# Reciprocal spread as pairs of 64-row matmuls, two argument banks and a new TensorE order in a two-layer interaction kernel

## The diff under test

The spread splits each 128-row matmul group into two of 64 rows: j = 0 on rows 0 to 63 into one bank, j = 1 on rows 64 to 127 into another. To allow it, the strips of the sums are permuted (`sum_tile`), and `psB` has two banks. The argument chunks have two banks in turn where they had three by a table. The k sum of the first layer is four matmuls of 32 columns by 50 instead of one of 128 by 200, and its copy goes from ScalarE to VectorE. TensorE's order is rewritten. For tiles before the first one, GpSimd makes the next arguments ahead of weighting, and ScalarE exponentiates earlier. The read-back of z is cut by fields into five pieces for all four blocks, not for the first alone.

```diff
+ARG_BANKS = 2
-MISC = 6
+MISC = 5
+JK = J // 4
+def starts(t):
+    return isinstance(t, int) and t < 0
+def sum_tile(ul):
+    return 2 * (ul % 2) + ul // 2
-        psA = pb("psA", [P, 3, 512])
+        psA = pb("psA", [P, ARG_BANKS, 512])
-        psB = pb("psB", [P, 512])
+        psB = pb("psB", [P, 2, 512])
...
             def store_ks(T):
-                sp.dma_start(out[bass.ds(T * BT, BT), 0:J], ks[:]).then_inc(ks_stored, 16)
+                for j in range(4):
+                    sp.dma_start(out[bass.ds(T * BT, BT), JK * j:JK * (j + 1)], ks[32 * j:32 * j + BT]).then_inc(ks_stored, 16)
...
-                bank = ARG_BANK[c]
-                if pos(n * CHUNKS + c - ARG_BACK[c] + 1):
-                    pe.wait_ge(exp_done, n * CHUNKS + c - ARG_BACK[c] + 1)
+                bank = c % ARG_BANKS
+                if pos(n * CHUNKS + c - ARG_BANKS + 1):
+                    pe.wait_ge(exp_done, n * CHUNKS + c - ARG_BANKS + 1)
...
             def sums(t, h, e):
-                        mm = nc.tensor.matmul(psS[32 * ul:32 * ul + 32, 0:G], ...
+                        mm = nc.tensor.matmul(psS[32 * sum_tile(ul):32 * sum_tile(ul) + 32, 0:G], ...
...
             def spread(t, h, p):
                     for j in range(2):
-                        mm = nc.tensor.matmul(psB[:, j * G:(j + 1) * G], bck[:, h, 2 * p + j, :], r_part[:, n, :],
-                                              start=n == 0 and j == 0, stop=n == 2, skip_group_check=True)
+                        rows = slice(64 * j, 64 * j + 64)
+                        mm = nc.tensor.matmul(psB[:, j, 0:G], bck[rows, h, 2 * p + j, :], r_part[rows, n, :],
+                                              start=n == 0, stop=n == 2)
...
             def l0_transpose(T, j):
-                if pos(MISC * T + j - 1):
-                    pe.wait_ge(misc_used, MISC * T + j - 1)
+                if pos(MISC * T + (0, 0, 1, 2)[j]):
+                    pe.wait_ge(misc_used, MISC * T + (0, 0, 1, 2)[j])
...
-            def l0_ksum(T):
-                pe.wait_ge(misc_used, MISC * T + 5)
-                nc.tensor.matmul(psM[:, 1, 0:J], ones_k[:], o0[:], start=True, stop=True).then_inc(misc_done, 1)
+            def l0_ksum(T, t):
+                pe.wait_ge(misc_used, MISC * (T + 1))
+                for j in range(4):
+                    mm = nc.tensor.matmul(psS[32 * j:32 * j + 32, G:G + JK], ones_k[:, 0:32], o0[:, JK * j:JK * (j + 1)],
+                                          start=True, stop=True, skip_group_check=True)
+                mm.then_inc(ks_done, 1)
...
         # TensorE's body, second part of last_chunks
-                        chunks(7)
-                        l0_product(T, 9, 11)
                         spread(t - 1, 1, 1)
-                        chunks(8)
-                        l0_product(T, 11, NCH0)
-                        chunks(9)
+                        chunks(7)
+                        product(9, 11)
+                        chunks(8, 9)
+                        product(11, NCH0)
...
         # h == 0, new order
+                        chunks(0, 1)
+                        sums(t - 1, 1, ...)
+                        chunks(2, 3)
+                        ksum(t - 2, 1, ...)
+                        chunks(4)
+                        l0_transpose(T, 0); l0_transpose(T, 1)
+                        chunks(5)
+                        spread(t - 1, 0, 0)
+                        chunks(6)
+                        l0_transpose(T, 2); l0_transpose(T, 3)
+                        chunks(7)
+                        product(0, 2)
+                        chunks(8)
+                        product(2, 4)
+                        spread(t - 1, 0, 1)
+                        chunks(9)
+                        product(4, 6)
         # h == 1, new order
+                        chunks(0)
+                        l0_ksum(t + 2, t)
+                        sums(t, 0, ...)
+                        chunks(1, 2)
+                        ksum(t - 1, 0, ...)
+                        chunks(3)
+                        spread(t - 1, 1, 0)
+                        chunks(4)
+                        product(6, 8)
+                        chunks(5)
+                        product(8, 9)
+                        chunks(6)
...
         # ScalarE's body
-                    if h == 1 and live(t + 4):
+                    if h == (0 if starts(t) else 1) and live(t + 4):
                         exp0(t + 4, s)
...
         # GpSimd's body
+                if starts(t) and live(t + 5):
+                    args0(t + 5, 1 - s)
                 if live(t + 4):
                     weight0(t + 4, s)
...
-                if live(t + 5):
+                if live(t + 5) and not starts(t):
                     args0(t + 5, 1 - s)
...
             for n in range(1, B // P):
-                load_z(n)
+                for k in (0, 1, 2, 3, 4):
+                    load_z(n, k)
...
-                pe.wait_ge(z_loaded[n % 2], 32 * BT * ((n - 1) // 2 + 1))
```

More of the change, by code:

```diff
@@ L29 @@
 CHUNKS = FA * 2
-ARG_BANK = [0, 1, 2, 1, 0, 2, 1, 0, 1, 2]
-ARG_BACK = [3, 3, 3, 2, 4, 3, 3, 3, 2, 4]
+ARG_BANKS = 2
 Q_STEPS, Q_DIFFS, Q_CASTS = 2, 3, 4
-MISC = 6
+MISC = 5
+JK = J // 4
 Z_DMAS = 8
@@ L97, in cin_kernel @@
         zS = sb("zS", [P, 2, 2 * G])
-        ks = sb("ks", [BT, J])
+        ks = sb("ks", [P, JK])
         s0 = sb("s0", [P, 2, 3, F])
@@ L168, in cin_kernel @@
         q_casts = sem("q_casts")
+        ks_done = sem("ks_done")
+        ks_copied = sem("ks_copied")
         ks_stored = sem("ks_stored")
-        z_loaded = [sem(f"z_loaded{n}") for n in range(2)]
-        z_piece = [sem(f"z_piece{k}") for k in range(len(Z_PIECES))]
+        z_piece = [[sem(f"z_piece{n}_{k}") for k in range(len(Z_PIECES))] for n in range(2)]
         z_added = sem("z_added")
@@ L261, in store_ks @@
             def store_ks(T):
-                sp.wait_ge(misc_used, MISC * (T + 1))
-                sp.dma_start(out[bass.ds(T * BT, BT), 0:J], ks[:]).then_inc(ks_stored, 16)
+                sp.wait_ge(ks_copied, T + 1)
+                for j in range(4):
+                    sp.dma_start(out[bass.ds(T * BT, BT), JK * j:JK * (j + 1)], ks[32 * j:32 * j + BT]).then_inc(ks_stored, 16)
             def body(t, s):
@@ L274, in body @@
                     read_q(t + 1, 1 - s)
-                if live(t + 2):
-                    store_ks(t + 2)
+                if live(t + 1):
+                    store_ks(t + 1)
                 if live(t - 2):
@@ L287, in _, with load_z @@
             zb = E[:].rearrange("p (n s) a g -> p n (s a g)", n=2)
[L289 to L296, removed]
+            def load_z(n, k):
                 lo, hi = Z_PIECES[k]
@@ L299, in load_first @@
                     rows = slice(32 * b, 32 * (b + 1))
-                    dst = zb[rows, 0, lo * G:hi * G] if lo < F else arg0[rows, 0]
-                    sp.dma_start(dst.rearrange("p (f g) -> p f g", g=G), z_dram[0:32, lo:hi, b]).then_inc(z_piece[k], 16)
+                    dst = zb[rows, n % 2, lo * G:hi * G] if lo < F else arg0[rows, n % 2]
+                    sp.dma_start(dst.rearrange("p (f g) -> p f g", g=G), z_dram[32 * n:32 * (n + 1), lo:hi, b]).then_inc(z_piece[n % 2][k], 16)
             def between(t):
@@ L314, in between @@
                         sp.wait_ge(z_stored[s], 16 * Z_DMAS * (TILES // 2 - 2))
-                    load_first(0)
-                    load_first(1)
+                    load_z(0, 0)
+                    load_z(0, 1)
                     sp.wait_ge(v_built, TILES)
@@ L322, in between @@
                     for k in range(2, len(Z_PIECES)):
-                        load_first(k)
+                        load_z(0, k)
             tiles_of(sp, body, between)
-            sp.wait_ge(ks_stored, 16 * TILES)
+            sp.wait_ge(ks_stored, 64 * TILES)
             for n in range(1, B // P):
@@ L370, in sums @@
                     for ul in range(GU):
-                        mm = nc.tensor.matmul(psS[32 * ul:32 * ul + 32, 0:G], ones_f[:, h], E[:, e, fa, ul * G:(ul + 1) * G],
+                        mm = nc.tensor.matmul(psS[32 * sum_tile(ul):32 * sum_tile(ul) + 32, 0:G], ones_f[:, h], E[:, e, fa, ul * G:(ul + 1) * G],
                                               start=h == 0 and fa == 0, stop=h == 1 and fa == FA - 1, skip_group_check=True)
@@ L427, in l0_product @@
                     mm.then_inc(misc_done, 1)
-            def l0_ksum(T):
-                pe.wait_ge(misc_used, MISC * T + 5)
-                nc.tensor.matmul(psM[:, 1, 0:J], ones_k[:], o0[:], start=True, stop=True).then_inc(misc_done, 1)
+            def l0_ksum(T, t):
+                pe.wait_ge(misc_used, MISC * (T + 1))
+                if pos(T):
+                    pe.wait_ge(ks_copied, T)
+                if pos(t):
+                    pe.wait_ge(part_step, 4 * t)
+                for j in range(4):
+                    mm = nc.tensor.matmul(psS[32 * j:32 * j + 32, G:G + JK], ones_k[:, 0:32], o0[:, JK * j:JK * (j + 1)],
```

(84 more changed lines are left out.)

## What the kernel has to compute

```python
# inputs (512, 40, 32); two layers, each with wq, wk, wv, cw (200 outputs)
for wq, wk, wv, cw in params:
    x0_wk = inputs * wk
    x0_wv = inputs * wv
    xi_wq = res * wq
    phi = jnp.einsum('bfk,bgk->bkfg', x0_wk, xi_wq)
    alpha = jax.nn.softmax(phi, axis=2)
    x = alpha * jnp.transpose(x0_wv, (0, 2, 1))[:, :, :, None]
    x = x.reshape(Bb, Kk, -1)
    out = jnp.einsum('bkc,cj->bjk', x, cw[0])
    outs.append(out)
    res = out
return jnp.concatenate(outs, axis=1).sum(axis=-1)
```

## The kernel as it stood

| what | value |
|---|---|
| time, median of 3 runs | 2764.55 us (2763.01 to 2765.64) |
| the profiled execution: time, span | 2765.25 us, 2763.4 us |
| TensorE matmuls busy | 2684.7 us (97%) |
| TensorE weight loads busy | 2207.6 us (80%) |
| GpSimd busy | 2103.2 us (76%) |
| VectorE busy | 2040.9 us (74%) |
| ScalarE busy | 1780.0 us (64%) |
| mean granted TensorE clock | 0.99 |

### One profiled run, no edit

How to read it: one execution, slowest core, us unless ns; L and a number is a source line. 1 busy time by engine, 2 the same in 40 slices (tenths; PEclk the granted TensorE clock), 3 DMA queues, 4 the chain that set the end, 5 groups by cost and what they waited for, 6 DMA issues and landing times.

```text
span 2763.4 us, 103507 instructions
## 1 busy us (share of the span) xinstructions
PE 2684.7 (97%) x34688; PEld 2207.6 (80%) x34688; DVE 2040.9 (74%) x2441; ACT 1780.0 (64%) x4225; POOL 2103.2 (76%) x1737
## 2 busy tenths in 40 slices
PE   4999999999999999999999999999999999999879
PEld 3788888888888888888888888888888888888579
DVE  3687777787777777787877787778777787877610
ACT  3666666666667666666666666667666666666422
POOL 7978788878888888878787888888888878786000
PEclk8999999999999999999999999999999999999989
DMA  3322222222222222222222222222222222223394
GB/s 131 108 58 50 62 48 63 49 58 53 57 55 55 55 57 55 55 56 53 60 48 63 49 60 50 57 55 55 55 57 55 55 56 54 58 49 100 91 196 78
DMA packets 417246, 178.17 MB, mean 64 GB/s; under 512 B 338992, under 2 KB 416304, under 8 KB 416432
## 3 DMA queue, kind: packets, MB, share of 16 engines
q1 hardware_dynamic: 417200, 177.54, 28.0%
HBM read 96.59 MB, written 80.77 MB: 64 GB/s over the span
## 4 chain that ended last, share of the span: by engine, by line
PE 95%; DVE 2%; POOL 1%; SPq 1%; issue 1%; DMA 1%; ACT 0%; POOLq 0%; DVEq 0%
PE psM L425 21%; PE psS L371 17%; PE psA L355 17%; PE psZ L398 12%; PE psB L383 10%; PE psM L417 8%; PE psZ L403 3%; PE psA L444 3%; PE psM L431 2%; PE psM L459 1%; DVE E L845 1%; DMA arg<-z_dram 1%; POOL arg L733 0%; SPq L293 0%; POOL arg L705 0%
## 5 line engine op out<-in xcount | busy, mean ns | idle before, releaser
L580 ACT ACTIVATE E<-psA 128x400 f32<-128x400 f32 x2560 | 1166.6, 510 | 766.6 <-PE psA L355 764.8
L845 DVE TENSOR_TENSOR E<-E,psB 128x2000 f32<-128x2000 f32 x512 | 1138.9, 2224 | 315.8 <-PE psB L383 304.7
L425 PE MATMUL psM<-cw_sb,y0T 124*128 124x200 f32 (+1 forms) x3328 | 740.8, 343 | 0.0
L355 PE MATMUL psA<-q_st,a_diag 128*128 128x200 bf16 x5120 | 708.1, 251 | 3.2 <-ACT E L580 3.0
L355 PEld LDWEIGHTS psA<-q_st,a_diag 128*128 128x128 bf16 x5120 | 494.9, 119 | 106.9 <-issue 40.9
L425 PEld LDWEIGHTS psM<-cw_sb,y0T 124*128 124x128 f32 (+1 forms) x3328 | 532.4, 191 | 17.2 <-ACT y0T L591 0.3
L371 PE MATMUL psS<-E,ones_f 128*32 128x200 f32 x10240 | 488.5, 335 | 0.8 <-ACT E L580 0.8
L735 POOL TENSOR_TENSOR arg<-arg,s 128x1600 f32<-128x1600 f32 x128 | 465.6, 3637 | 10.0
L733 POOL TENSOR_TENSOR arg<-arg,rec 128x1600 f32<-128x1600 f32 x128 | 368.9, 2882 | 105.5 <-DVE rec L810 105.5
L371 PEld LDWEIGHTS psS<-E,ones_f 128*32 128x32 f32 x10240 | 305.5, 109 | 121.2 <-ACT E L580 1.3
L398 PE MATMUL psZ<-E,v_st 128*32 128x200 f32 x8192 | 393.3, 332 | 0.0
(11 more groups left out here) (47 smaller groups left out, 2228.9 us busy)
## 6 DMA issues: line engine op xcount, KB each, us to landing
q_st<-q_parts SPq DMA_DIRECT2D x256, 200.0 KB, 3.6
a_diag<-a_parts SPq DMA_DIRECT2D x2048, 3.8 KB
q_parts<-q_out SPq DMA_DIRECT2D x128, 250.0 KB, 2.0
q_parts<-q_out SPq DMA_DIRECT2D x128, 100.0 KB, 2.0
z_dram<-zS SPq DMA_DIRECT2D x512, 25.0 KB, 2.0
E<-z_dram SPq DMA_DIRECT2D x12, 1000.0 KB, 13.8
z_dram<-zS SPq DMA_DIRECT2D x512, 12.5 KB, 1.4
q_parts<-q_out SPq DMA_DIRECT2D x128, 50.0 KB, 1.8
```

What stands on the lines that cost most here:

```text
L355: mm = nc.tensor.matmul(psA[:, bank, j * G:(j + 1) * G], a_diag[:, s, u, :, fa], q_st[:, s, u, :], start=True, stop=True)
L425: mm = nc.tensor.matmul(psM[:, 0, 0:J], y0T[0:n, c, :], cw0_sb[0:n, c, :], start=i == 0, stop=i == NCH0 - 1)
L580: nc.scalar.activation(E[:, e, c // 2, (c % 2) * 2 * G:(c % 2 + 1) * 2 * G], psA[:, ARG_BANK[c], 0:2 * G], ACT.Exp).then_inc(exp_done, 1)
L845: v.tensor_tensor(x, x, psB[:, 0:2 * G].unsqueeze(1).to_broadcast((P, FA, 2 * G)), ALU.mult).then_inc(norm_done, 1)
```

## A guess before measuring

The prediction took TensorE to bound the steady loop. From 2764.6 us it subtracted 50 for the tiles (0.4 us each over 126) and 22 for the ends, giving 2692 us, range 2620 to 2765.

## Timing with the edit

Slower: a run takes 1.1% more time than it did.

The changed kernel takes 2794.56 us (median of 4 runs, 2793.90 to 2794.89) against 2765.01 us: a ratio of 1.0108, 95% interval 1.009 to 1.0125. It is slower by 30 us, and the time lies outside the forecast range.

A forecast was written before the change was run, and what follows sets the result against it.

The forecast's parts named there:

- TensorE is the bound, and its time a tile is what counts.: Steady loop: TensorE is busy without a break, and each of about 20 tiles in 400 us costs it 19.9 us.
- With little lost to the two argument banks, since the chunks stand at least one copy-out apart, the tile gains 0.4 us.: Steady loop: two argument banks cost little, so savings less switch costs leave 0.4 us a tile, about 50 us over 126 tiles.
- 1.1 us from the spread: Spread, 2.2 us a tile: two 64-row matmuls side by side halve it at best, freeing 1.1 us a tile.
- 0.3 from the k sum: Small k sum, 0.5 us a tile: four 32-column strips of 50 columns each free about 0.3 us.
- 0.2 from the transposes: Transposes in the tile: their relaxed waits may free 0.2 us more.
- 12 switches of 0.1 us: Array shape changes: 8 more around four spreads, 4 more between sums and z product, 1.2 us a tile lost.
- The ends give 22 us.: Start and end: the 42 us first-layer wait shrinks by about 12, the 15 us z load wait by perhaps 10.
- The way to the other side: pairs don't overlap and switches cost 0.15 us, 2800 us.: Strongest case against, in the tile: it loses 0.5 us, time about 2800 us; slower in any way had chance 0.16.

## Afterwards

### Why the prediction was wrong, and where its sum was right

The main cause of the measured outcome is one wait of TensorE for VectorE, once a tile. The new order puts the fourth spread of a tile ahead of an argument chunk and two products of the first layer, 0.9 us of TensorE's work, that had stood between it and the third spread. The fourth spread overwrites PSUM that VectorE's third multiply, 2.24 us, still reads. That costs about 0.69 us a tile, and TensorE's waits for this multiply went from 6.5 to 84.3 us over the run. With this one spread put back behind the chunk and the two products, the kernel took 2734.5 us instead of 2794.6; with the two products also moved ahead of that chunk, so that chunks 6 and 7 are not neighbours, it took 2703.9 us, 12 above the forecast. In the kernel before, moving the spread alone made 2764.3 into 2848.6 us. (One more chunk and one more product, some 0.5 us, also left the stretch between the third and the fourth spread; with the spread put back, that alone brings no new wait: 5.9 us over the run, as in the kernel before.)

Point by point:

- *TensorE is the bound, and its time a tile is what counts.* Right for the kernel before (busy in 400.0 of the 400 us from 1200 to 1600). After the change TensorE had idle time in each tile: its busy time fell by 40 us in the whole run while the run grew by 30.
- *"With little lost to the two argument banks, since the chunks stand at least one copy-out apart, the tile gains 0.4 us."* This is the step that failed, and less by what it says than by what it leaves out: of the waits that a new order can bring it looked only at that of the argument banks, and put the others at nothing without a reason. The spread has a wait too, for the multiply ahead of it. The trace of before had all that was needed. Two tiles of it, VectorE's third multiply and the weight loads of the fourth spread:

```profile
1398.05 2.18 DVE L845 TENSOR_TENSOR E<-E,psB 128x2000 f32<-128x2000 f32 x1
1400.28 0.47 PEld L383 LDWEIGHTS psB<-r_part,bck 128*128 128x128 bf16 x6
...
1417.56 2.18 DVE L845 TENSOR_TENSOR E<-E,psB 128x2000 f32<-128x2000 f32 x1
1420.04 0.61 PEld L383 LDWEIGHTS psB<-r_part,bck 128*128 128x128 bf16 x6
```

  The multiply ended 0.05 us ahead of the spread's first weight load in one tile (1400.23 against 1400.28) and 0.30 us in the next (1419.74 against 1420.04), and so on in turn. There was no room to move the spread 0.9 us forward. The tile lost 0.27 us (19.92 to 20.18) in place of gaining 0.4.
- *The rest of the tile's sum: 1.1 us from the spread, 0.3 from the k sum, 0.2 from the transposes, less 12 switches of 0.1 us.* The total came out, its terms only in part. Without the wait the changed tile would be 20.18 - 0.69 = 19.49 us, 0.43 less than before, and the kernel with the spread put back and chunks 6 and 7 kept apart measured 19.49 us. The k sum fell from 2.5% of 19.9 us, 0.50, to 1.1% of 20.2 us, 0.22, as forecast. The transposes fell from 9.0%, 1.79, to 7.1%, 1.43 us, which is 0.36 and not 0.2. The row-tiled pairs with their eight switches, 1.1 - 0.8 = 0.3 us by the forecast, gave 0.13: in the kernel with the fourth spread put back, full rows again made the tile 19.88 us in place of 19.75, and the kernel 16 us longer. Putting the z product right behind the sums took out two column switches and freed 0.26 us there where 0.2 was forecast; by that the four added ones cost about 0.5 and not 0.4, an estimate. These terms make about 0.25 us of gain, so some 0.2 of the 0.43 us have no measured source, and that the total agrees with the forecast is in part luck.
- *The ends give 22 us.* Mostly wrong. At the start GpSimd does make the next arguments earlier, but the first weighted arguments then come 3 us later (the first transpose begins at 24.2 us, not 21.3), and the fourth set at 79.1 us, not 74.2: the time is spent ahead of the product that TensorE needs first. TensorE's wait for weighted arguments grew from 42.1 to 50.2 us, where it should have shrunk by 12. At the end the 14.9 us wait for the load of z is gone, more than the 10 forecast, but the last tiles, which have no first layer left to fill the waits, run longer: from 2600 to 2650 us the granted clock had a mean of 0.82, with stretches at the lower of its two levels, 1.2 GHz (0.50 from 2615 to 2618 us, after 3 us in which TensorE was busy for 1.5), and a set of sums took up to 3.6 us in place of 1.9. The last tiles of before, between 2500 and 2640 us, ran at 0.99. From the loop's end on the kernel is only 7 us shorter. Which of the order and the clock weighs more in that stretch was not separated.
- *The way to the other side: pairs don't overlap and switches cost 0.15 us, 2800 us.* The time came out near that figure, by another mechanism. The pairs overlap (0.37 us to the next matmul in place of 0.52), and a switch costs 0.11 to 0.13 us.

The Trainium skill, TensorEngine Tiling (Array Packing), Key Properties, says that a change of the tiling mode drains TensorE. The trace fits that, with 0.31 us from the chunk ahead into the spread in place of 0.20 and a slower way out.

### What to carry to other kernels

When the order of an engine's instructions is rewritten, write down for each moved piece the instruction of another engine that it must wait for, its end in the trace of before, and the slack, over several tiles; a piece can't go forward by more than its slack without a wait, here 0.05 and 0.30 us in turn where it was moved 0.9. Work of the same engine that stands between two links of a chain such as spread, multiply, spread is not in the way: it is what hides the multiply. A short set of tiled matmuls, here six, lost most of its overlap to entering and leaving the tiling (some 0.23 of 0.26 us), so grouping such sets may pay if the waits allow it. Look at what the grouping starves: here joining the sums and the z product left ScalarE without chunks for 3 us and cost 96 us in all. With two buffers used in turn, put other work between two uses: moving two products in between argument chunks 6 and 7 alone was worth 31 us.

### What the runs showed of the hardware

- Six 64-row matmuls of 200 bf16 columns, in pairs on the two row halves and into two banks, take 0.37 us to the next 128-row matmul against 0.52 us for six of 128 rows, but begin 0.31 us instead of 0.20 us behind the start of the pair ahead, and the pair behind takes 0.20 instead of 0.17 us. If the pairs halve the 0.52 us in full, a change of the array's shape is about 0.11 us each way, an estimate.
- A change from 128-column to 32-column matmuls and back is 0.26 us in all, much the same.
- Four fp32 k sums of 32 by 50, issued as eight instructions, take 0.11 us from their start to the next set of 32-column matmuls (1414.67 to 1414.78 us in the trace after).
